# Score groups, chunk maxima and low parts re-placed in a two-stage attention block

## The chip, the cores and the metric

One Trainium2 chip, 8 cores, each with 2 of the 16 batch items and all weights; no traffic between cores. The metric is the device time of the slowest core in microseconds (us).

## The reference

Everything is float32. Per item there are 256 queries of width 128, 16 heads of width 64, and 1601 context rows of width 96:

```python
h = _ln(x, g1, be1)
x = _attn(h, h, Wq1, Wk1, Wv1, Wo1, bo1) + x          # self attention, 256 keys
h = _ln(x, g2, be2)
x = _attn(h, context, Wq2, Wk2, Wv2, Wo2, bo2) + x    # cross attention, 1601 keys
h = _ln(x, g3, be3)
y = h @ Wp + bp
a, gate = (y[..., :FF_HID], y[..., FF_HID:])
x = a * jax.nn.gelu(gate, approximate=False) @ W2 + b2 + x

# _attn: sim = q k^T * scale; attn = softmax(sim); (attn v) @ Wo + bo
```

## The kernel before

Each core runs 16 self steps (2 items x 8 pairs of heads), then 16 cross steps, then the feed-forward. Products are made of float32r terms: each operand is split into a high part and a low part (the value less its high part). In a cross step the 1601 keys are 13 tiles in 7 groups; for each group TensorE makes scores in psA or psB in turn ("S0" to "S6"), ScalarE writes the exponentials twice (XF in float32, XH as the high part), VectorE or GpSimd subtracts to give XL, and TensorE multiplies all of it with the values into psO and psM ("V0" to "V6", two groups behind the scores). The row maximum of the next step is taken beside this: eight small products (chunks 0 to 7) into psS, each reduced by VectorE before the next may write psS. Key products of later steps ("K") also take psA or psB in turn. Each engine runs its instructions in program order, so the place of a chunk in TensorE's order decides what stands behind it when psS isn't free. The last self steps take the eight chunks of cross step 0, the first query and key products of the cross stage, and the accumulation of the last self outputs.

Of the kernel before, what the change touches and what calls it, by code (L numbers as in the profile page):

```python
# [11 lines left out]
P = 128  # L12
# [84 lines left out]
def xattn_block(nc, x, ctxT, ctxN, wq1, wk1, wv1, wo1, wqT2, wkT2, wvT2, wo2, wp, w2,  # L97
# [30 lines left out]
    with es:  # L128
# [167 lines left out]
        def low_done(gg):  # L296

            step, g = divmod(gg, f2.G)
            if g in POOLED:
# [6 lines left out]
        f1.ops = [psB[:, 0:BANK], psB[:, BANK:2 * BANK]]  # L306
# [16 lines left out]
                  (NS, "products"), (NS, "values")]  # L323
        early_max = {place: i for i, place in enumerate(places)}
# [22 lines left out]

        def key_bank(s, j):

            return psS if s == 0 else f2.stbuf[ring_of["keys", s, j] % 2]  # L350
# [105 lines left out]
        def _(pe):  # L456
# [53 lines left out]
            def ring_free(n):  # L510

                if n >= 2:
                    pe.wait_ge(*ring[n - 2])
                elif n == 0:
                    pe.wait_ge(f1.exp_done, 2 * NS + 1)
                else:
                    pe.wait_ge(f1.acc_done, 2 * (NS + f1.L) + 1)
                    pe.wait_ge(f1.ev_rdy, NS + 3)

            def project_k(f, s, j):  # L520
# [5 lines left out]
                if s > 0:  # L526
                    ring_free(ring_of["keys", s, j])
                wH, wL, wE = (wk[a][s % 2] for a in range(3))
# [17 lines left out]
            def max_scores(f, s, c):  # L546

                n = f.C * s + c
                if n:
                    pe.wait_ge(f.s_used, n)  # L550
                if c == 0:
                    pe.wait_ge(f.q_hi, s + 1)
                    if s:
                        pe.wait_ge(f.m_rdy, s)
                        pe.wait_ge(f.q_lo, s + 1)
                    if s >= 3:
                        pe.wait_ge(f.ev_rdy, 2 * (s - 2))
                t, k0 = f.chunks[c]
                pe.wait_ge(f.k_hi, key_count(s, 0) if s and k0 in (0, HALF) else all_keys(s))
                for hh, r in enumerate(own):  # L560
                    last = mm(psS[:, hh * BANK:hh * BANK + SW], qH[slot(f, s)][r, t * P:(t + 1) * P],  # L561
                              K2H[s % 2][r, k0:k0 + SW], start=True, stop=True)
# [97 lines left out]
            def values(f, s, g):  # L660

                gg, par = f.G * s + g, at(s)[3]
                b = gg % 3
                n = len(f.groups[g])
                pe.wait_ge(f.exp_done, 2 * gg + 2)
                if g == 0:
                    if s == 0:
                        pe.wait_ge(f1.o_sb, NS + 2)
                        pe.wait_ge(f.q_lo, 2)
# [6 lines left out]
                def product(v, w, probs, first=False, last=False):  # L676

                    for i, (k, rows) in enumerate(f.groups[g]):
                        for bank, r in ((psO, slice(0, LOW)), (psM, slice(LOW, rows))):
                            done = mm(bank[0:w, :].rearrange("p (h q) -> p h q", h=2), v[r, k, 0:w],  # L680
                                      tile_of(probs, r, i), start=first and g == 0 and i == 0,
                                      stop=last and g == f.G - 1 and i == n - 1)
                    return done

                product(cv[0][par], CT + 1, XH[b], first=True)
                product(cv[1][par], CT, XH[b])
                pe.wait_ge(*low_done(gg))
                product(cv[0][par], CT + 1, XL[b], last=True).then_inc(f.av_done, 1)

            def project_o(f, s, e, hh):  # L690
# [4 lines left out]
                if s == 0 and hh == 0:  # L695
                    pe.wait_ge(ld_o, 16)
                    pe.wait_ge(cst_pool, 1)
                elif hh == 1:
# [4 lines left out]
                for t in range(NT):  # L703
                    c = hh * NQ + t * P
                    last = mm(f.ops[hh][:, t * (D + 1):(t + 1) * (D + 1)], osb[0:w, c:c + P],
# [45 lines left out]
            def self_step(f, s):  # L751
# [3 lines left out]
                if s + 1 < NS:  # L755
# [9 lines left out]
                    if s - 1 in KEYS:  # L765
                        pe.wait_ge(f2.k_lo, KEYS.index(s - 1) + 1)
# [3 lines left out]
                early_maxima(s, "scores")  # L770
                if s >= 2:
# [10 lines left out]
                if s in later_products:  # L782
# [4 lines left out]
                    weight_products(*later_products[s])  # L787
                if s in KEYS:
                    pe.wait_ge(f.m_rdy, s + 2)
                    pe.wait_ge(f.vl_rdy, s + 2)  # L790
                    if s == PREP2 + 1:
                        pe.wait_ge(f2.hT_rdy, 1)
                    if s == FIRSTQ:
                        pe.wait_ge(f2.q_lo, 1)
                    project_k(f2, 0, KEYS.index(s))

            def next_operands(f, s):
# [7 lines left out]
                if s == FIRSTQ:  # L805
                    project_query(f2, 0)
                if s == SECONDQ:
                    project_query(f2, 1)
                if s in (TURNED, PREP2 + 1):
                    pe.wait_ge(f.m_rdy, s + 2)  # L810
                    prepare(*((f, 1) if s == TURNED else (f2, 0)), tbank)
# [10 lines left out]
            def cross_step(f, s):  # L822
# [9 lines left out]
                if s == 0:  # L832
                    project_k(f, 1, 0)
                else:
                    values(f, s - 1, 5)
                maxima("V5")
                score_tiles(f, s, 1)
                if s:
                    values(f, s - 1, 6)
                if more:  # L840
                    project_k(f, s + 1, 1)
                maxima("K1")
                for g in range(2, 6):
# [4 lines left out]
                    values(f, s, g - 2)  # L848
                    maxima("V%d" % (g - 2))
# [90 lines left out]
            project_o(f1, NS - 1, 1, 0)  # L940
            project_o(f1, NS - 1, 1, 1)
# [11 lines left out]
            for hh, bank in enumerate((psM, psO)):  # L953
                project_pair(f2, NS - 1, range(hh * NT, (hh + 1) * NT),
# [18 lines left out]
        def _(act):  # L973
# [53 lines left out]
            def divided(f, s, e):  # L1027
# [3 lines left out]
                for t in range(NT):  # L1031
                    last = nc.scalar.activation(osum[e][:, t, :], f.ops[1][:, t * (D + 1):t * (D + 1) + D], ACT.Copy,
# [48 lines left out]
            def self_step(f, s):  # L1081
# [7 lines left out]
                if s == FIRSTQ:  # L1089
                    q_high(f2, 0, slot(f2, 0))  # L1090
# [4 lines left out]
                if s == TURNED:  # L1095
                    prepare(f, 1, 1, tbank)
                if s == PREP2 + 1:
                    prepare(f2, 0, 0, tbank)
                if s >= 1:
                    o_out(f, s - 1)  # L1100
# [9 lines left out]
            def cross_step(f, s):  # L1110
# [3 lines left out]
                if s == 0:  # L1114
                    key_high(f, 1, 0)
# [64 lines left out]
            divided(f1, NS - 1, 1)  # L1180

            for s in range(NS):
                cross_step(f2, s)
            nc.scalar.activation(warm[:, :], cols[:, 0:1], ACT.Gelu)
# [9 lines left out]
        def _(dve):  # L1194
# [22 lines left out]
            def chunk_max(f, s, c):  # L1217
# [3 lines left out]
                                        halves(psS)[:, :, 0:SW], AX.X, ALU.max).then_inc(f.s_used, 1)  # L1221
# [72 lines left out]
            def self_accumulate(f, s):  # L1294
# [3 lines left out]

                dve.wait_ge(f.op_ps, 2 * (s + f.L) + 3)
                dve.wait_ge(f.ev_rdy, s + 3)  # L1300
                o = psB[:, :].rearrange("p (h c) -> p h c", h=2)[:, :, 0:NT * (D + 1)]
                o = o.rearrange("p h (t d) -> p h t d", t=NT)
                nc.vector.reciprocal(rec[:, :, :], o[:, :, :, D]).then_inc(f.rec_rdy, 1)
                dve.wait_ge(f.rec_rdy, s + 3)
                dve.wait_ge(f.add_done, s + 4)
                for t in range(NT):
                    last = nc.vector.scalar_tensor_tensor(out=xacc[par][:, t, :], in0=o[:, 0, t, 0:D],
                                                          scalar=rec[:, 0, t:t + 1], in1=xacc[par][:, t, :],
                                                          op0=ALU.mult, op1=ALU.add)
                last.then_inc(f.acc_done, 2)  # L1310

            def prepare_stats(f, b):
# [14 lines left out]
                last.then_inc(f.st_rdy, 1)  # L1327
                dve.wait_ge(f.st_rdy, 2 * b + 2)
# [17 lines left out]
            def self_step(f, s):  # L1346
# [4 lines left out]
                if s and normed_in(s - 1):  # L1351
                    prepare_xn(*normed_in(s - 1))
                if s - 1 == TURNED:
                    prepare_low(f, 1, 1)
                if s - 1 == PREP2 + 1:
                    prepare_low(f2, 0, 0)
                if s >= 2:
                    self_accumulate(f, s - 2)
                early_maxima(s, "products")
# [4 lines left out]
                if s == FIRSTQ:  # L1364
                    q_low(f2, 0, slot(f2, 0))
                if s not in POOL_LOW:
                    p_low(f, s)
                if s + 2 < NS:
                    q_low(f, s + 2, slot(f, s + 2))
                if s == SECONDQ:  # L1370
# [12 lines left out]
            def cross_step(f, s):  # L1383
# [19 lines left out]
                if more:  # L1403
                    key_low(f, s + 1, 1)
                maxima(2, 3)
# [20 lines left out]
                cross_low(f, s, 5)  # L1426
# [4 lines left out]
            def last_product(f):  # L1431

                s, par = NS - 1, NB - 1
                join_values(f, s)
# [34 lines left out]
            def ff_stats_of(b):  # L1469
# [10 lines left out]
                dve.wait_ge(ff.st_rdy, 2 * b + 2)  # L1480
                nc.vector.tensor_scalar(ff_ve[:, :], ff_mv[:, :, 1], EPS, None, ALU.add).then_inc(ff.ve_rdy, 1)  # L1481
# [89 lines left out]
        def _(pool):  # L1571
# [53 lines left out]
            def norm_factor(f, b):  # L1625

                pool.wait_ge(f.ve_rdy, b + 1)
# [125 lines left out]

            def cross_step(f, s):
# [14 lines left out]
                if s == f.G + 1:  # L1769
                    ff_split_weights(0)  # L1770
                if s == f.G + 2:
                    ff_split_weights(1)
                cross_low(f, s, 3)
# [122 lines left out]
```

## Time and profile before

| | |
|---|---|
| time, median of 3 runs | 501.22 us (500.31 to 502.12) |
| the profiled execution | 500.62 us, span of its slowest core 498.8 us |
| TensorE matmul busy | 461.7 us, 93% of the span |
| VectorE busy | 343.8 us, 69% |
| ScalarE busy | 332.9 us, 67% |
| GpSimd busy | 325.3 us, 65% |
| DMA | mean 20 GB/s |

Busy times are summed over the span; an engine that is not busy either waits for a semaphore or has no record there. A wait is put down to the line of the instruction that waited and to the instruction that released it. The self stage ends near 137 us, cross steps take about 20 us each until about 480 us, and the feed-forward ends the kernel.

### The profile page before, as it was taken

How to read it: one execution, taken by the hardware profiler on the slowest of the kernel's cores; microseconds unless marked ns; L12 is line 12 of the kernel's file. 1: busy time of each engine (PE TensorE's matmuls, PEld its weight loads, DVE VectorE, ACT ScalarE, POOL GpSimd, SP SyncE). 2: the span in 40 equal slices, each digit the busy share in tenths (PEclk: the TensorE clock that was granted, in tenths of full speed). 3: DMA queues.
4: the chain of work that ended last, by engine and by line, in shares of the span. 5: the costliest groups of instructions: out<-in, count | busy, mean ns of one | idle time of the engine just before them, and what ended most of it. 6: DMA issues, size and time to landing. Idle time of an engine off the chain costs nothing. (4 is left out here: it accounts for less than half of the span.)

```text
span 498.8 us, 11943 instructions; the slowest of 8 cores (493.8 to 498.8 us)
## 1 busy us (share of the span) xinstructions
PE 461.7 (93%) x4738; PEld 390.8 (78%) x4738; DVE 343.8 (69%) x504; ACT 332.9 (67%) x483; POOL 325.3 (65%) x352
## 2 busy tenths in 40 slices
PE   6899998988978998999999999999988998999997
PEld 6789997866767877788788778877777877787886
DVE  3687777773677677777767677776777667776444
ACT  2578886653656676776767677675746776776762
POOL 4459888362747594957779995777857593954651
PEclk9999999997899999999999999999989999999999
DMA  8953004200000000000000000000000000000000
GB/s 183 177 117 55 1 1 108 74 3 0 1 1 1 1 2 1 2 2 3 1 1 1 1 1 3 2 1 1 1 1 1 1 2 1 2 2 1 1 1 22
DMA packets 15794, 9.80 MB, mean 20 GB/s; under 512 B 11260, under 2 KB 14460, under 8 KB 15740
## 3 DMA queue, kind: packets, MB, share of 16 engines
q1 hardware_dynamic: 15308, 8.90, 8.2%
q8 instruction: 39, 0.64, 0.5%
q10 hardware_dynamic: 432, 0.14, 0.1%
q14 instruction: 15, 0.12, 0.1%
HBM read 8.77 MB, written 0.26 MB: 18 GB/s over the span
## 5 line engine op out<-in xcount | busy, mean ns | idle before, releaser
L1703 POOL TENSOR_TENSOR XL<-XF,XH 124x1024 fp32r<-124x1024 f32 x64 | 153.5, 2405 | 42.9 <-ACT XH L1061 40.9
L1220 DVE TENSOR_REDUCE mx<-psS 128x2 f32<-128x804 f32 x128 | 127.3, 994 | 78.4 <-PE psS L561 78.4
L1060 ACT ACTIVATE XF<-psA 124x1024 f32<-124x1024 f32 (+1 forms) x57 | 55.1, 966 | 42.1 <-PE psA L617 42.0
L1060 ACT ACTIVATE XF<-psB 124x1024 f32<-124x1024 f32 (+1 forms) x55 | 53.0, 964 | 35.3 <-PE psB L617 35.2
L680 PE MATMUL psO<-XH,cvH 64*97 64x512 f32 x208 | 67.7, 399 | 0.7 <-DVE osb L1278 0.7
L680 PE MATMUL psM<-XH,cvH 60*97 60x512 f32 (+1 forms) x208 | 67.9, 400 | 0.0
L680 PE MATMUL psO<-XL,cvH 64*97 64x512 f32 x208 | 66.1, 391 | 1.0 <-POOL XL L1703 1.0
L680 PE MATMUL psM<-XL,cvH 60*97 60x512 f32 (+1 forms) x208 | 66.3, 392 | 0.0
L680 PE MATMUL psM<-XH,cvL 60*96 60x512 f32 (+1 forms) x208 | 66.2, 392 | 0.0
L680 PE MATMUL psO<-XH,cvL 64*96 64x512 f32 x208 | 66.1, 391 | 0.0
L1751 POOL TENSOR_TENSOR xacc<-osum,xacc 128x256 f32<-128x256 f32 x30 | 29.5, 982 | 55.0 <-issue 49.3
L1266 DVE TENSOR_TENSOR XL<-XF,XH 124x1024 fp32r<-124x1024 f32 (+1 forms) x48 | 57.2, 1220 | 8.3 <-ACT XH L1061 8.3
L561 PE MATMUL psS<-K2H,qH 64*128 64x402 f32 x256 | 49.8, 378 | 14.0 <-DVE mx L1220 10.4
L1061 ACT ACTIVATE XH<-psA 124x1024 fp32r<-124x1024 f32 (+1 forms) x57 | 54.8, 962 | 0.0
L1061 ACT ACTIVATE XH<-psB 124x1024 fp32r<-124x1024 f32 (+1 forms) x55 | 52.8, 960 | 0.0
L561 PEld LDWEIGHTS psS<-K2H,qH 64*128 64x128 f32 x256 | 24.9, 186 | 30.3 <-DVE mx L1220 21.7
L680 PEld LDWEIGHTS psO<-XL,cvH 64*97 64x97 f32 x208 | 32.8, 158 | 12.3 <-POOL XL L1703 1.9
L680 PEld LDWEIGHTS psO<-XH,cvL 64*96 64x96 f32 x208 | 33.1, 159 | 10.5
L680 PEld LDWEIGHTS psM<-XH,cvL 60*96 60x96 f32 (+1 forms) x208 | 33.1, 159 | 2.1
L680 PEld LDWEIGHTS psM<-XL,cvH 60*97 60x97 f32 (+1 forms) x208 | 32.8, 158 | 2.4
L680 PEld LDWEIGHTS psO<-XH,cvH 64*97 64x97 f32 x208 | 30.1, 160 | 3.6 <-ACT XH L1061 0.8
L680 PEld LDWEIGHTS psM<-XH,cvH 60*97 60x97 f32 (+1 forms) x208 | 30.3, 161 | 0.1
(249 smaller groups left out, 1253.4 us busy)
## 6 DMA issues: line engine op xcount, KB each, us to landing
c_in<-in_ctxN SPq DMA_DIRECT2D x2, 558.0 KB
wvo<-in_wo SPq DMA_DIRECT2D x1, 512.0 KB, 12.2
raw_a<-in_wo SPq DMA_DIRECT2D x2, 256.0 KB, 7.1
raw_b<-in_wqT SPq DMA_DIRECT2D x2, 256.0 KB, 5.5
raw_b<-in_wkT SPq DMA_DIRECT2D x4, 128.0 KB, 3.7
raw_b<-in_wkT SPq DMA_DIRECT2D x8, 64.0 KB, 3.6
wqk<-in_wp SPq DMA_DIRECT2D x1, 512.0 KB, 5.3
cA_in<-in_ctxT SPq DMA_DIRECT2D x2, 200.5 KB
```

Of the source, the lines that this page charges most:

```text
L561: last = mm(psS[:, hh * BANK:hh * BANK + SW], qH[slot(f, s)][r, t * P:(t + 1) * P], K2H[s % 2][r, k0:k0 + SW], start=True, stop=True)
L680: done = mm(bank[0:w, :].rearrange("p (h q) -> p h q", h=2), v[r, k, 0:w], tile_of(probs, r, i), start=first and g == 0 and i == 0, stop=l ...
L1060: nc.scalar.activation(group_of(XF[b], g), src, ACT.Exp).then_inc(f.exp_done, 1)
L1061: nc.scalar.activation(group_of(XH[b], g), src, ACT.Exp).then_inc(f.exp_done, 1)
L1220: nc.vector.tensor_reduce(mx[:, :, :].rearrange("p (h t) c -> p h t c", h=2)[:, :, c % NT, c // NT], halves(psS)[:, :, 0:SW], AX.X, ALU.ma ...
L1266: nc.vector.tensor_tensor(lo, full, f32(hi), ALU.subtract).then_inc(f.pl_rdy, 1)
L1703: nc.gpsimd.tensor_tensor(lo, full, f32(hi), ALU.subtract).then_inc(f.pp_rdy, 1)
L1751: nc.gpsimd.tensor_tensor(xacc[par][:, :, :], osum[hh][:, :, :], xacc[par][:, :, :], ALU.add).then_inc(f.add_done, 1)
```

## The change

The order in a cross step and the split of the low parts:

```diff
-        maxima_at = {"V5": 0, "K1": 1, "V0": 2, "S3": 3, "V1": 4, "V2": 5, "S5": 6, "V3": 7}
+        maxima_at = {"S1": 0, "V5": 1, "K1": 2, "V0": 3, "V1": 4, "S4": 5, "V2": 6, "S5": 7}
-        POOLED, OWN = (0, 1, 3, 4), (2, 5, 6)      # low parts of GpSimd, of VectorE
+        POOLED, OWN = (0, 1, 4), (2, 3, 5, 6)
...
# TensorE, cross_step
                 score_tiles(f, s, 0)
                 if s == 0:
+                    project_o(f1, NS - 1, 1, 0)
+                    project_o(f1, NS - 1, 1, 1)
                     project_k(f, 1, 0)
-                else:
+                score_tiles(f, s, 1)
+                maxima("S1")
+                if s:
                     values(f, s - 1, 5)
-                maxima("V5")
-                score_tiles(f, s, 1)
-                if s:
+                    maxima("V5")
                     values(f, s - 1, 6)
                 if more:
                     project_k(f, s + 1, 1)
+                if s == 0:
+                    maxima("V5")
                 maxima("K1")
                 for g in range(2, 6):
                     score_tiles(f, s, g)
                     maxima("S%d" % g)
...
-                    values(f, s, g - 2)
-                    maxima("V%d" % (g - 2))
+                    values_high(f, s, g - 2)
+                    if g < 4:
+                        maxima("V%d" % (g - 2))
+                    values_low(f, s, g - 2)
+                    if g >= 4:
+                        maxima("V%d" % (g - 2))
...
# VectorE, cross_step
                 if s == 0:
                     key_low(f, 1, 0)
-                maxima(0)
+                maxima(0, 1)
                 if s >= 1:
                     join_values(f, s - 1)
-                maxima(1)
+                maxima(2)
+                if more:
+                    key_low(f, s + 1, 1)
...
-                if more:
-                    key_low(f, s + 1, 1)
-                maxima(2, 3)
+                maxima(3)
                 cross_low(f, s, 2)
...
                 maxima(4, 5)
-                if s == 2:
-                    prepare_low(f, 1, 1)
-                if s == PREPF + 2:
-                    ff_turned(0)
+                cross_low(f, s, 3)
                 maxima(6, 7)
                 if more:
                     join_max(f, s + 1)
+                cross_low(f, s, 5)
+                if more:
                     max_rows(f, s + 1)
                 if s + 2 < NS:
                     key_low(f, s + 2, 0)
                 if more and s >= 1:
                     denominators(f, s - 1)
-                cross_low(f, s, 5)
                 cross_low(f, s, 6)
```

The banks of the eight early chunks of cross step 0 and of its first keys, and of the last self projection:

```diff
-        f1.ops = [psB[:, 0:BANK], psB[:, BANK:2 * BANK]]
+        ops = [[psB[:, 0:BANK], psB[:, BANK:2 * BANK]], [psM[:, :], psO[:, :]]]   # [1]: last self step
+        FREE_A = 3
+        def max_bank(s, c):
+            return psA if s == 0 and c >= FREE_A and (c - FREE_A) % 2 == 0 else psS
         def key_bank(s, j):
-            return psS if s == 0 else f2.stbuf[ring_of["keys", s, j] % 2]
+            return psB if s == 0 else f2.stbuf[ring_of["keys", s, j] % 2]
...
# max_scores: what a chunk waits for
-                if n:
+                if s or 0 < c < FREE_A:
                     pe.wait_ge(f.s_used, n)
+                elif c > FREE_A:
+                    pe.wait_ge(f.s_used, n - 1)
+                elif c == FREE_A:
+                    pe.wait_ge(f1.exp_done, 2 * NS + 1)
...
# TensorE, between the stages
                 self_step(f1, s)
+            early_maxima(NS, "products")
             project_o(f1, NS - 2, 0, 0)
             project_o(f1, NS - 2, 0, 1)
-            early_maxima(NS, "products")
+            early_maxima(NS, "values")
             self_values(f1, NS - 1, 1, 0)
-            early_maxima(NS, "values")
             self_values(f1, NS - 1, 1, 1)
...
-            project_o(f1, NS - 1, 1, 0)
-            project_o(f1, NS - 1, 1, 1)
             turn_max(f2, 0)
...
# VectorE, between the stages (self_accumulate is split into self_reciprocal and self_add)
-            self_accumulate(f1, NS - 2)
+            self_add(f1, NS - 3)
             early_maxima(NS, "products")
+            self_reciprocal(f1, NS - 2)
             early_maxima(NS, "values")
             join_max(f2, 0)
             max_rows(f2, 0)
+            self_add(f1, NS - 2)
             self_accumulate(f1, NS - 1)
```

The small vector work: two additions of EPS and two subtractions that give low parts of the turned, normed rows (128x256) are now GpSimd's instead of VectorE's. At the end ScalarE copies psO to osb in two halves, and VectorE adds psM to each half:

```diff
+            def turned_low(f, b, par):
...
+                nc.gpsimd.tensor_tensor(kT[1][par][:, :], hT[par][:, :], f32(kT[0][par][:, :]),
+                                        ALU.subtract).then_inc(f.kl_rdy, 1)
...
# ScalarE, behind the last cross step
+            for hh in range(2):
+                c = slice(hh * NQ, (hh + 1) * NQ)
+                nc.scalar.activation(osb[0:CT + 1, c], psO[0:CT + 1, c], ACT.Copy).then_inc(f2.o_sb, 1)
...
# VectorE, last_product
-                join_values(f, s)
+                for hh in range(2):
+                    dve.wait_ge(f.o_sb, NS + hh)
+                    c = slice(hh * NQ, (hh + 1) * NQ)
+                    nc.vector.tensor_tensor(osb[0:w, c], psM[0:w, c], osb[0:w, c], ALU.add).then_inc(f.o_sum, 1)
```

## Rows read from the trace of the kernel before

**Rows 1.** Busy time by stretch; x is instructions, PEclk the granted clock.

```profile
core 4: us, PE busy (x) PEld busy (x) DVE busy (x) ACT busy (x) POOL busy (x), PEclk, DMA share, GB/s
...
122.00:128.00 6.00, 4.82 (x36) 4.31 (x36) 1.90 (x2) 3.01 (x4) 4.05 (x5) 0.50 0.01 3
...
134.00:140.00 6.00, 4.13 (x44) 3.00 (x42) 5.53 (x8) 3.31 (x4) 5.53 (x5) 1.00 0.00 0
```

**Rows 2.** Waits of TensorE's matmuls, 180 to 460 us: total, times, longest.

```profile
PE psS L561 <- DVE mx L1220: 5.9, 12, 1.9
PE psO L680 <- POOL XL L1703: 1.0, 2, 0.8
```

**Rows 3.** Part 5 of the page: busy, mean ns | idle before, releaser.

```profile
L1703 POOL TENSOR_TENSOR XL<-XF,XH 124x1024 fp32r<-124x1024 f32 x64 | 153.5, 2405 | 42.9 <-ACT XH L1061 40.9
L1220 DVE TENSOR_REDUCE mx<-psS 128x2 f32<-128x804 f32 x128 | 127.3, 994 | 78.4 <-PE psS L561 78.4
...
L1266 DVE TENSOR_TENSOR XL<-XF,XH 124x1024 fp32r<-124x1024 f32 (+1 forms) x48 | 57.2, 1220 | 8.3 <-ACT XH L1061 8.3
```

More of the change, by code:

```diff
@@ L515, in ring_free @@
                     pe.wait_ge(f1.exp_done, 2 * NS + 1)
+                    pe.wait_ge(f2.s_used, f2.C)
                 else:
-                    pe.wait_ge(f1.acc_done, 2 * (NS + f1.L) + 1)
-                    pe.wait_ge(f1.ev_rdy, NS + 3)
+                    pe.wait_ge(f1.acc_done, 2 * (NS + f1.L) - 1)
+                    pe.wait_ge(f1.ev_rdy, NS + 2)
             def project_k(f, s, j):
@@ L527, in project_k @@
                     ring_free(ring_of["keys", s, j])
+                else:
+                    pe.wait_ge(f1.acc_done, 2 * (KEYS[j] - 2 + f1.L) + 3)
+                    pe.wait_ge(f1.ev_rdy, KEYS[j] + 2)
                 wH, wL, wE = (wk[a][s % 2] for a in range(3))
@@ L560, in max_scores @@
                 for hh, r in enumerate(own):
-                    last = mm(psS[:, hh * BANK:hh * BANK + SW], qH[slot(f, s)][r, t * P:(t + 1) * P],
+                    last = mm(max_bank(s, c)[:, hh * BANK:hh * BANK + SW], qH[slot(f, s)][r, t * P:(t + 1) * P],
                               K2H[s % 2][r, k0:k0 + SW], start=True, stop=True)
@@ L667, in values @@
                     if s == 0:
-                        pe.wait_ge(f1.o_sb, NS + 2)
-                        pe.wait_ge(f.q_lo, 2)
+                        pe.wait_ge(f1.acc_done, 2 * (NS + f1.L) + 1)
+                        pe.wait_ge(f1.ev_rdy, NS + 3)
                     else:
@@ L674, in values, with values_low, value_product @@
                         pe.wait_ge(f.cv_rdy, s // NP + 1)
[L676 to L686, printed above, removed]
-                pe.wait_ge(*low_done(gg))
-                product(cv[0][par], CT + 1, XL[b], last=True).then_inc(f.av_done, 1)
+                value_product(f, g, cv[0][par], CT + 1, XH[gg % 3], first=True)
+                value_product(f, g, cv[1][par], CT, XH[gg % 3])
+            def values_low(f, s, g):
+                gg, par = f.G * s + g, at(s)[3]
+                pe.wait_ge(*low_done(gg))
+                value_product(f, g, cv[0][par], CT + 1, XL[gg % 3], last=True).then_inc(f.av_done, 1)
+            def value_product(f, g, v, w, probs, first=False, last=False):
+                n = len(f.groups[g])
+                for i, (k, rows) in enumerate(f.groups[g]):
+                    for bank, r in ((psO, slice(0, LOW)), (psM, slice(LOW, rows))):
+                        done = mm(bank[0:w, :].rearrange("p (h q) -> p h q", h=2), v[r, k, 0:w],
+                                  tile_of(probs, r, i), start=first and g == 0 and i == 0,
+                                  stop=last and g == f.G - 1 and i == n - 1)
+                return done
+            def values(f, s, g):
+                values_high(f, s, g)
+                values_low(f, s, g)
             def project_o(f, s, e, hh):
@@ L697, in project_o @@
                     pe.wait_ge(cst_pool, 1)
+                elif s == NS - 1:
+                    pe.wait_ge(f2.q_hi, 2)
+                    pe.wait_ge(f2.q_lo, 2)
                 elif hh == 1:
@@ L704, in project_o @@
                     c = hh * NQ + t * P
-                    last = mm(f.ops[hh][:, t * (D + 1):(t + 1) * (D + 1)], osb[0:w, c:c + P],
+                    last = mm(ops[s == NS - 1][hh][:, t * (D + 1):(t + 1) * (D + 1)], osb[0:w, c:c + P],
                               wvo[0][0:w, 2 * p + hh, :], start=True, stop=True)
@@ L770, in self_step @@
                 early_maxima(s, "scores")
+                if s - 1 in KEYS:
+                    pe.wait_ge(f2.k_lo, KEYS.index(s - 1) + 1)
                 if s >= 2:
@@ L787, in self_step @@
                     weight_products(*later_products[s])
-                if s in KEYS:
[L789 to L794, printed above, removed]
+                if s == PREP2 + 1:
+                    pe.wait_ge(f.m_rdy, s + 2)
+                    prepare(f2, 0, tbank)
+                if s == FIRSTQ:
+                    project_query(f2, 0)
+                if s in KEYS:
                     project_k(f2, 0, KEYS.index(s))
@@ L804, in next_operands @@
                     project_q(f, s + 2, slot(f, s + 2), (s + 2) // NP % 2)
-                if s == FIRSTQ:
-                    project_query(f2, 0)
                 if s == SECONDQ:
                     project_query(f2, 1)
-                if s in (TURNED, PREP2 + 1):
+                if s == TURNED:
                     pe.wait_ge(f.m_rdy, s + 2)
-                    prepare(*((f, 1) if s == TURNED else (f2, 0)), tbank)
+                    prepare(f, 1, tbank)
             def early_maxima(s, place):
@@ L953, in _ @@
             for hh, bank in enumerate((psM, psO)):
+                pe.wait_ge(f2.o_sum, NS + 1)
                 project_pair(f2, NS - 1, range(hh * NT, (hh + 1) * NT),
@@ L1031, in divided @@
                 for t in range(NT):
-                    last = nc.scalar.activation(osum[e][:, t, :], f.ops[1][:, t * (D + 1):t * (D + 1) + D], ACT.Copy,
+                    last = nc.scalar.activation(osum[e][:, t, :], ops[s == NS - 1][1][:, t * (D + 1):t * (D + 1) + D], ACT.Copy,
                                                 scale=rec[:, 1, t:t + 1])
@@ L1096, in self_step @@
                     prepare(f, 1, 1, tbank)
+                if s >= 1:
+                    o_out(f, s - 1)
                 if s == PREP2 + 1:
                     prepare(f2, 0, 0, tbank)
-                if s >= 1:
-                    o_out(f, s - 1)
+                if s == FIRSTQ:
+                    q_high(f2, 0, slot(f2, 0))
                 if s in later_products:
@@ L1114, in cross_step @@
                 if s == 0:
+                    divided(f1, NS - 1, 1)
                     key_high(f, 1, 0)
@@ L1179, in _ @@
             o_out(f1, NS - 1)
-            divided(f1, NS - 1, 1)
             for s in range(NS):
                 cross_step(f2, s)
+            act.wait_ge(f2.av_done, f2.G * NS)
+            act.wait_ge(f2.op_ps, NS - 1)
+            for hh in range(2):
+                c = slice(hh * NQ, (hh + 1) * NQ)
+                nc.scalar.activation(osb[0:CT + 1, c], psO[0:CT + 1, c], ACT.Copy).then_inc(f2.o_sb, 1)
             nc.scalar.activation(warm[:, :], cols[:, 0:1], ACT.Gelu)
@@ L1220, in chunk_max @@
                 nc.vector.tensor_reduce(mx[:, :, :].rearrange("p (h t) c -> p h t c", h=2)[:, :, c % NT, c // NT],
-                                        halves(psS)[:, :, 0:SW], AX.X, ALU.max).then_inc(f.s_used, 1)
+                                        halves(max_bank(s, c))[:, :, 0:SW], AX.X, ALU.max).then_inc(f.s_used, 1)
             def join_max(f, s):
@@ L1292, in denominators, with self_reciprocal, self_add @@
                                          "p (k d) -> p k d", d=D + 1)[:, :, D]).then_inc(f.rec_rdy, 1)
-            def self_accumulate(f, s):
+            def self_reciprocal(f, s):
+                dve.wait_ge(f.op_ps, 2 * (s + f.L) + 3)
+                dve.wait_ge(f.ev_rdy, s + 3)
+                dve.wait_ge(f.acc_done, 2 * (s + f.L) + 1)
+                if s < NS - 1:
+                    o = psB[:, :].rearrange("p (h c) -> p h c", h=2)[:, :, 0:NT * (D + 1)]
+                    last = nc.vector.reciprocal(rec[:, :, :], o.rearrange("p h (t d) -> p h t d", t=NT)[:, :, :, D])
+                else:
+                    for hh in range(2):
+                        last = nc.vector.reciprocal(rec[:, hh, :], ops[1][hh][:, 0:NT * (D + 1)].rearrange(
+                            "p (t d) -> p t d", t=NT)[:, :, D])
+                last.then_inc(f.rec_rdy, 1)
+            def self_add(f, s):
                 par = s // NP % 2
                 dve.wait_ge(f.xi, s // NP + 1)
[L1299 to L1303, printed above, removed]
                 dve.wait_ge(f.rec_rdy, s + 3)
@@ L1306, in self_accumulate @@
                 for t in range(NT):
-                    last = nc.vector.scalar_tensor_tensor(out=xacc[par][:, t, :], in0=o[:, 0, t, 0:D],
+                    last = nc.vector.scalar_tensor_tensor(out=xacc[par][:, t, :],
+                                                          in0=ops[s == NS - 1][0][:, t * (D + 1):t * (D + 1) + D],
                                                           scalar=rec[:, 0, t:t + 1], in1=xacc[par][:, t, :],
@@ L1310, in self_accumulate @@
                 last.then_inc(f.acc_done, 2)
+            def self_accumulate(f, s):
+                self_reciprocal(f, s)
+                self_add(f, s)
             def prepare_stats(f, b):
@@ L1327, in prepare_stats @@
                 last.then_inc(f.st_rdy, 1)
+                if (f.n, b) == (2, 1):
+                    return
                 dve.wait_ge(f.st_rdy, 2 * b + 2)
@@ L1350, in self_step @@
                 early_maxima(s, "scores")
-                if s and normed_in(s - 1):
-                    prepare_xn(*normed_in(s - 1))
+                if s == TURNED:
+                    prepare_xn(f, 1)
                 if s - 1 == TURNED:
                     prepare_low(f, 1, 1)
+                if s == NS - 1:
+                    self_reciprocal(f, s - 2)
+                elif s >= 2:
+                    self_accumulate(f, s - 2)
+                early_maxima(s, "products")
                 if s - 1 == PREP2 + 1:
                     prepare_low(f2, 0, 0)
-                if s >= 2:
-                    self_accumulate(f, s - 2)
-                early_maxima(s, "products")
                 if s + 1 < NS:
@@ L1363, in self_step @@
                 early_maxima(s, "values")
-                if s == FIRSTQ:
-                    q_low(f2, 0, slot(f2, 0))
+                if s == PREP2 + 1:
+                    prepare_xn(f2, 0)
                 if s not in POOL_LOW:
@@ L1369, in self_step @@
                     q_low(f, s + 2, slot(f, s + 2))
+                if s == FIRSTQ:
+                    q_low(f2, 0, slot(f2, 0))
                 if s == SECONDQ:
@@ L1433, in last_product @@
                 s, par = NS - 1, NB - 1
-                join_values(f, s)
+                w = f.DV + 1
+                for hh in range(2):
+                    dve.wait_ge(f.o_sb, NS + hh)
+                    c = slice(hh * NQ, (hh + 1) * NQ)
+                    nc.vector.tensor_tensor(osb[0:w, c], psM[0:w, c], osb[0:w, c], ALU.add).then_inc(f.o_sum, 1)
                 ff_product(0, 0)
@@ L1625, in norm_factor @@
             def norm_factor(f, b):
+                if (f.n, b) == (2, 1):
+                    pool.wait_ge(f.st_rdy, 2 * b + 2)
+                    nc.gpsimd.tensor_scalar(ve[:, :], mv[:, :, 1], EPS, None, ALU.add).then_inc(f.ve_rdy, 1)
                 pool.wait_ge(f.ve_rdy, b + 1)
@@ L1752, in add_products, with ff_turned_low @@
                                             ALU.add).then_inc(f.add_done, 1)
+            def turned_low(f, b, par):
+                pool.wait_ge(f.hT_rdy, b + 1)
+                pool.sem_inc(pool_on, 1)
+                pool.wait_ge(f.kh_rdy, b + 1)
+                nc.gpsimd.tensor_tensor(kT[1][par][:, :], hT[par][:, :], f32(kT[0][par][:, :]),
+                                        ALU.subtract).then_inc(f.kl_rdy, 1)
+            def ff_turned_low(b):
+                pool.wait_ge(ff.hh_rdy, b + 1)
+                pool.sem_inc(pool_on, 1)
+                pool.wait_ge(ff.h_rdy, b + 1)
+                nc.gpsimd.tensor_tensor(ff_hT[1][b][:, :], ff_h[:, :], f32(ff_hT[0][b][:, :]),
+                                        ALU.subtract).then_inc(ff.hT_rdy, 1)
             def cross_step(f, s):
@@ L1768, in cross_step @@
                     stage_q(f, s + 2)
[L1769 to L1773, printed above, removed]
                 if s == PREPC:
@@ L1776, in cross_step @@
                 cross_low(f, s, 4)
+                if s == 0:
+                    norm_factor(f, 1)
+                if s == 2:
+                    turned_low(f, 1, 1)
+                if s == PREPF + 2:
+                    ff_turned_low(0)
                 if s < PREPC:
@@ L1780, in cross_step @@
                     split_values(f, 1, s + 1)
-                if s == 0:
-                    norm_factor(f, 1)
+                if s == PREPC + 1:
+                    ff_split_weights(0)
+                if s == PREPC + 2:
+                    ff_split_weights(1)
                 if s == PREPF:
@@ L1806, in ff_norm_factor @@
             def ff_norm_factor(b):
+                if b == 0:
+                    pool.wait_ge(ff.st_rdy, 2)
+                    nc.gpsimd.tensor_scalar(ff_ve[:, :], ff_mv[:, :, 1], EPS, None, ALU.add).then_inc(ff.ve_rdy, 1)
                 pool.wait_ge(ff.ve_rdy, b + 1)
```

10 lines of the change are left out of this document (1 added, 9 removed).

## Prediction

> TensorE bounds the kernel: its matmuls are busy for 461.7 of 498.8 us, and the change leaves that work whole. What it can win is idle time of TensorE, 37 us in all.
>
> In the cross stage, 180 to 460 us, matmuls waited 5.9 us for a chunk's reduction to free psS and 1.0 us for a GpSimd low part [rows 2]. Spreading the chunks takes away the short gap at S3, and the second score group right behind the first gives ScalarE its work earlier, so that the third group waits less for psA. Against this stands a new order on VectorE: low part 3 (1.22 us) now lies between chunks 5 and 6, each reduction takes 0.99 us [rows 3], and only one score group stands between chunks 6 and 7, so TensorE may wait some 0.9 us at chunk 7 in each step where the reductions run behind. GpSimd loses 16 low parts of 2.4 us and VectorE takes them at 1.22 us, 20 us more on an engine busy for 69% of the span; neither is the bound. I count the cross stage as a win of 2 us: most of the 5.9 and 1.0 us recovered, over half of it given back at chunk 7.
>
> Between the stages TensorE was busy for only 4.13 of 6 us at 134 to 140 us, while VectorE was busy for 5.53 [rows 1]. A second bank for the chunks and the last accumulation moved behind them should give back 2 us. In 122 to 128 us the granted clock was 0.50, that is 1.2 GHz [rows 1]; I count nothing for it, though denser work there could win some us more. The end wins about 0.4 us from halves on two engines.
>
> Sum: 501.2 - 2 - 2 - 0.4 = 496.8 us.
>
> The strongest way to slower: the wait at chunk 7 comes whole in all 15 steps, 0.9 x 15 = 13.5 us, against some 9 us recovered, which ends near 505 us.
>
> I predict 496.8 us, range 488 to 503 us; faster by over 0.3% 0.66, within 0.3% 0.15, slower by over 0.3% 0.19.

## The result and the profile after

The kernel after takes 486.97 us (485.46 to 488.70, 4 runs) against 500.76 us (500.12 to 502.12, 4 runs) for the kernel before: the ratio is 0.9722, 95% interval 0.9677 to 0.9768. The profiled execution's slowest core has a span of 486.1 us. The page after, head and parts 1 and 5 (busy and mean ns of one | idle before, releaser):

```profile
span 486.1 us, 11932 instructions; the slowest of 8 cores (481.0 to 486.1 us)
## 1 busy us (share of the span) xinstructions
PE 459.5 (95%) x4738; PEld 393.0 (81%) x4738; DVE 348.2 (72%) x517; ACT 333.9 (69%) x485; POOL 294.9 (61%) x340
...
L1251 DVE TENSOR_REDUCE mx<-psS 128x2 f32<-128x804 f32 x125 | 124.2, 994 | 56.7 <-PE psS L574 55.3
L1759 POOL TENSOR_TENSOR XL<-XF,XH 124x1024 fp32r<-124x1024 f32 x48 | 116.6, 2430 | 68.3 <-ACT XH L1088 68.1
L1297 DVE TENSOR_TENSOR XL<-XF,XH 124x1024 fp32r<-124x1024 f32 x64 | 76.0, 1188 | 7.2 <-ACT XH L1088 7.2
```

TensorE's busy time is 459.5 us against 461.7, with the same 4738 matmuls, so about 10 of the 12.7 us of span are idle time that TensorE no longer has, and 2.2 us are busy time. GpSimd lost the 16 low parts that VectorE took [rows 3]. Against [rows 2], 180 to 460 us, TensorE's waits after:

```profile
PE psS L574 <- DVE mx L1251: 8.0, 13, 0.7
PE psS L738 <- DVE mR L1277: 0.8, 1, 0.8
PE psO L700 <- DVE osb L1309: 0.7, 1, 0.7
```

By this row alone the change failed: the wait for a chunk's reduction grew from 5.9 to 8.0 us, with 13 waits of at most 0.7 us where 12 of at most 1.9 us had been. The list before has more rows than [rows 2] shows:

```profile
PE psB L617 <- ACT XH L1061: 1.4, 6, 0.3
PE psA L617 <- ACT XH L1061: 1.4, 6, 0.3
PE psB L617 <- DVE K2L L1205: 1.0, 1, 1.0
```

These and the 1.0 us for a GpSimd low part are gone after, so the whole list falls from 11.5 to 9.5 us, still far less than the gain. Where the time went is seen step by step. The start of a step is TensorE's product that turns the row maxima (mneg, one in each cross step); these are read from TensorE's rows in the order of time, and the table has the distances in us. Runs 1 to 6 are the experiments below.

| | before, core 3 | after, core 3 | run 2, small work alone, core 2 | run 6, hand-over alone, core 2 | run 3, after with small work back, core 4 | run 5, after with both back, core 3 | run 4, after with low part 3 back, core 7 |
|---|---|---|---|---|---|---|---|
| start of the first cross step | 118.8 | 116.2 | 117.5 | 114.8 | 113.7 | 115.8 | 114.9 |
| step 0 | 22.88 | 21.57 | 20.94 | 23.40 | 22.61 | 21.34 | 21.13 |
| step 1 | 22.51 | 21.64 | 22.44 | 22.46 | 21.64 | 21.19 | 21.18 |
| step 2 | 23.85 | 22.35 | 22.28 | 23.80 | 22.73 | 22.37 | 21.94 |
| step 4, a common one | 21.74 | 21.70 | 21.77 | 21.76 | 21.67 | 21.20 | 21.18 |
| step 9 | 22.78 | 21.69 | 22.81 | 22.78 | 21.67 | 21.23 | 21.20 |
| step 10 | 25.05 | 22.01 | 21.98 | 25.02 | 22.22 | 21.81 | 21.56 |
| step 11 | 22.61 | 21.81 | 22.56 | 22.60 | 21.81 | 21.33 | 21.35 |
| step 12 | 23.85 | 22.38 | 22.31 | 23.84 | 22.72 | 22.37 | 21.91 |
| steps 0 to 14 together | 337.9 | 327.1 | 329.8 | 338.3 | 329.0 | 321.3 | 319.9 |

On core 3, the cross steps gave 10.8 us and all ahead of them 2.6 us; last of all, from step 15 to the end, 1.3 us were lost. Each step takes about 22 us. The common step changed little (21.74 to about 21.65 us). Six steps, 0, 1, 2, 10, 11 and 12, took 140.75 us before and 131.76 after: 9.0 of the 10.8 us. Of the others, step 9 gave 1.1 us and step 14 0.9, step 7 lost 0.8, and the rest gave 0.6 together. In step 9 of the kernel before, a GpSimd weight split of 2.56 us stood ahead of low part 3, and TensorE waited 0.8 us for a low part; after the change the split has another place and this wait is gone.

### The profile page after: what moved, and what is told of

It is laid out like the page before. It is cut to its first block and busy times, and to the rows that moved or that the text cites. A ratio compares the mean times of both kernels' runs of the same rounds, so it can differ in the third digit from the quotient of the medians.

```text
span 486.1 us, 11932 instructions; the slowest of 8 cores (481.0 to 486.1 us)
## 1 busy us (share of the span) xinstructions
PE 459.5 (95%) x4738; PEld 393.0 (81%) x4738; DVE 348.2 (72%) x517; ACT 333.9 (69%) x485; POOL 294.9 (61%) x340
## 5 line engine op out<-in xcount | busy, mean ns | idle before, releaser
L1251 DVE TENSOR_REDUCE mx<-psS 128x2 f32<-128x804 f32 x125 | 124.2, 994 | 56.7 <-PE psS L574 55.3
L1759 POOL TENSOR_TENSOR XL<-XF,XH 124x1024 fp32r<-124x1024 f32 x48 | 116.6, 2430 | 68.3 <-ACT XH L1088 68.1
L1297 DVE TENSOR_TENSOR XL<-XF,XH 124x1024 fp32r<-124x1024 f32 x64 | 76.0, 1188 | 7.2 <-ACT XH L1088 7.2
L574 PE MATMUL psS<-K2H,qH 64*128 64x402 f32 x250 | 47.4, 366 | 11.0 <-DVE mx L1251 10.7
L1807 POOL TENSOR_TENSOR xacc<-osum,xacc 128x256 f32<-128x256 f32 x30 | 23.3, 778 | 46.9 <-issue 41.6
L574 PEld LDWEIGHTS psS<-K2H,qH 64*128 64x128 f32 x250 | 24.3, 185 | 22.9 <-DVE mx L1251 18.8
```

The lines of the kernel that those rows point to most:

```text
L574: last = mm(max_bank(s, c)[:, hh * BANK:hh * BANK + SW], qH[slot(f, s)][r, t * P:(t + 1) * P], K2H[s % 2][r, k0:k0 + SW], start=True, stop ...
L1251: nc.vector.tensor_reduce(mx[:, :, :].rearrange("p (h t) c -> p h t c", h=2)[:, :, c % NT, c // NT], halves(max_bank(s, c))[:, :, 0:SW], A ...
L1297: nc.vector.tensor_tensor(lo, full, f32(hi), ALU.subtract).then_inc(f.pl_rdy, 1)
L1759: nc.gpsimd.tensor_tensor(lo, full, f32(hi), ALU.subtract).then_inc(f.pp_rdy, 1)
L1807: nc.gpsimd.tensor_tensor(xacc[par][:, :, :], osum[hh][:, :, :], xacc[par][:, :, :], ALU.add).then_inc(f.add_done, 1)
```

## What held the long steps

In exactly these six steps of the kernel before, VectorE had a small operation that took far longer than it takes elsewhere. Its rows in step 10, core 3 (start, us, engine, line, operation, [idle before, releaser]):

```profile
354.97 1.00 DVE L1220 TENSOR_REDUCE mx<-psS 128x2 f32<-128x804 f32 x1 [0.55 <-PE psS L561]
355.88 1.22 DVE L1266 TENSOR_TENSOR XL<-XF,XH 124x1024 fp32r<-124x1024 f32 x1
357.01 0.48 DVE L1473 BATCH_NORM_STATS2 ff_stats<-xacc 128x6 f32<-128x128 f32 x2
357.64 0.25 DVE L1478 BATCH_NORM_AGGREGATE ff_mv<-ff_stats 128x2 f32<-128x6 f32 x2
357.92 1.86 DVE L1481 TENSOR_SCALAR ff_ve<-ff_mv 128x2 f32<-128x2 f32 x1
359.70 0.98 DVE L1220 TENSOR_REDUCE mx<-psS 128x2 f32<-128x804 f32 x1
```

and GpSimd's beside them:

```profile
355.95 1.47 POOL L1601 TENSOR_TENSOR wstL<-w2raw,wstH 128x128 fp32r<-128x128 f32 x1 [0.18 <-POOL wstH L1575]
357.38 4.71 POOL L1703 TENSOR_TENSOR XL<-XF,XH 124x1024 fp32r<-124x1024 f32 x2
```

The addition of EPS to 128x2 values took 1.86 us; the same operation on the same shape takes 0.17 us at 4.58 and at 483.87 us. GpSimd's row holds two low parts, 2.4 us each; the first began at 357.38 and so ended near 359.7, and the addition ended at 359.78. It didn't work for 1.86 us, it was held until GpSimd was done. The chunk's reduction behind it came at 359.70, and TensorE's chunk waited (waits of TensorE, same core, 341.7 to 366.8 us):

```profile
PE psS L561 <- DVE mx L1220: 1.9, 1, 1.9
```

This wait explains 1.9 us, but step 10 was 3.1 us longer than it is without the stall (21.96 us in run 1 below). The rest is the granted clock, which fell behind the wait. Same core, busy by stretch:

```profile
core 3: us, PE busy (x) PEld busy (x) DVE busy (x) ACT busy (x) POOL busy (x), PEclk, DMA share, GB/s
358.00:361.00 3.00, 1.10 (x10) 0.59 (x8) 2.68 (x2) 1.42 (x2) 3.00 (x2) 1.00 0.00 0
361.00:365.00 4.00, 4.00 (x32) 3.29 (x32) 2.00 (x2) 1.94 (x2) 2.58 (x4) 0.57 0.00 0
365.00:366.70 1.70, 1.70 (x24) 1.59 (x20) 1.17 (x2) 0.29 (x1) 0.00 (x0) 1.00 0.03 10
```

For 3.5 us of the four from 361 to 365 us the clock was at its lower level, 1.2 GHz, and a group of score products took 0.63 us and not 0.41. This time counts as busy: TensorE was busy for 22.8 us in step 10 and for 21.3 in the common step 4, with as many matmuls. All eight cores of this trace show such a fall in step 10. Run 6, which keeps the stall, shows it on all eight too; none of the six other traces shows it there on any core. In step 0 the same stall was followed by such a fall on cores 2 and 7 only.

The other five on this core: 1.86 us for the other EPS addition (step 0; 0.17 elsewhere), 1.94 and 1.93 us for the two normings of xn (steps 1 and 11; 0.60 to 1.08 elsewhere), 2.30 us each for the two subtractions of 128x256 (steps 2 and 12; 0.41 elsewhere). Each ran beside a GpSimd low part. In steps 1 and 11 it was not a chunk that came late: VectorE makes the low part of the next keys (K2L) behind the norming, and TensorE waited 1.0 us for it. The new order makes K2L ahead of the norming, which then takes 0.71 us. The subtraction in step 2 is the plainest, VectorE first, then GpSimd:

```profile
182.98 2.30 DVE L1343 TENSOR_TENSOR kTL<-hT,kTH 128x256 fp32r<-128x256 f32 x1
```

```profile
182.59 2.40 POOL L1703 TENSOR_TENSOR XL<-XF,XH 124x1024 fp32r<-124x1024 f32 x1 [0.40 <-ACT XH L1061]
```

182.59 and 2.40 give 184.99, when the low part is done; the subtraction ends at 185.28, 0.29 us later. It works the other way too: wstL above, a GpSimd operation of 0.46 us elsewhere, took 1.47 us because VectorE's low part (355.88, 1.22 us) was on. The reductions from psS, which overlap GpSimd all the time, keep 0.99 us in the mean.

The Trainium skill, "SBUF — State Buffer", section "Who interferes with whom", says that VectorE and GpSimd share one pair of ports as an exclusive lock for a whole instruction. By that section a VectorE operation with two inputs in SBUF needs it against a GpSimd operation that reads SBUF, and so does one such as tensor_scalar in its two-port mode, but never tensor_reduce. The rows agree: 1.86 and 2.30 us against 0.17 and 0.41, and 0.99 us for the reductions.

In the kernel after, step 10 of VectorE and then GpSimd:

```profile
348.11 0.47 DVE L1526 BATCH_NORM_STATS2 ff_stats<-xacc 128x6 f32<-128x128 f32 x2
348.73 0.25 DVE L1531 BATCH_NORM_AGGREGATE ff_mv<-ff_stats 128x2 f32<-128x6 f32 x2
348.89 0.97 DVE L1251 TENSOR_REDUCE mx<-psS 128x2 f32<-128x804 f32 x1
```

```profile
352.02 2.75 POOL L1759 TENSOR_TENSOR XL<-XF,XH 124x1024 fp32r<-124x1024 f32 x1 [1.76 <-ACT XH L1088]
354.73 0.22 POOL L1885 TENSOR_SCALAR ff_ve<-ff_mv 128x2 f32<-128x2 f32 x1
```

The reduction follows the statistics at once, and the addition is GpSimd's, 0.22 us.

## The experiments

**Run 1: the two EPS additions alone, on the kernel before**

```diff
# VectorE, prepare_stats and ff_stats_of
+                if (f.n, b) == (2, 1):
+                    return
...
-                dve.wait_ge(ff.st_rdy, 2 * b + 2)
-                nc.vector.tensor_scalar(ff_ve[:, :], ff_mv[:, :, 1], EPS, None, ALU.add).then_inc(ff.ve_rdy, 1)
# GpSimd, norm_factor and ff_norm_factor
+                    nc.gpsimd.tensor_scalar(ff_ve[:, :], ff_mv[:, :, 1], EPS, None, ALU.add).then_inc(ff.ve_rdy, 1)
```

> The kernel before with one thing moved: the two EPS additions (128x2) of the second item's norm and of the first feed-forward norm run on GpSimd, not on VectorE. Theory A (VectorE and GpSimd shut each other out): in the trace before, each of these 0.17 us additions took 1.86 us and ended with the GpSimd low part that ran beside it, and the chunk maxima behind them came late. Then cross step 0 falls from 22.9 us to about 22 and step 10 from 25.05 us to about 22.5, and the time falls by 2 to 4 us, to about 497.5 us. Theory B (the new places of the chunks and the low parts bring the gain): only 0.34 us of work leaves VectorE, so the time stays within 0.5 us of before, at 500.5 us.

496.38 us beside 501.46; ratio 0.9894 (0.9853 to 0.9936). Moving 0.34 us of work gave about 5 us. Step 10 fell from 25.05 to 21.96 us on every core, and no core's clock falls there any more. Step 0 fell from 22.9 to 20.92 us on core 1, the one core with the full clock in it, and took 22.0 to 23.1 us on the others, whose granted clock was low for a part of it. The rest stayed to 0.1 us. Theory A holds for both steps; it had put the gain too low, as it had no term for the clock.

**Run 2: all four small operations, on the kernel before**

```diff
# VectorE, cross_step (besides run 1)
-                if s == 2:
-                    prepare_low(f, 1, 1)
-                if s == PREPF + 2:
-                    ff_turned(0)
# GpSimd, behind cross_low(f, s, 4)
+                if s == 2:
+                    turned_low(f, 1, 1)
+                if s == PREPF + 2:
+                    ff_turned_low(0)
```

> As the run before, and the two subtractions of 128x256 (low part of the normed, turned rows; 0.41 us of work, 2.30 us each in the trace before) also on GpSimd: the whole small vector work of the change, alone. Theory A: steps 0, 2, 10 and 12 lose their excess over the common 21.74 us but for the transposes (steps 2 and 12 from 23.85 to about 22.5), and the time falls by 5 to 7 us, to about 495 us, which is half of the change's 13.8 us. Theory B: 1 us at most, 500 us.

491.76 us beside 501.46; ratio 0.9807 (0.9778 to 0.9837), more than theory A had said. Steps 2 and 12 fell by 1.5 us each, step 10 by 3.1; steps 1 and 11, whose norming stayed on VectorE beside a low part, kept 22.44 and 22.56 us. The four operations had been held for 7.2 us more than they take alone, and taking them off VectorE gave 9.7 us.

**Run 3: the kernel after, small work back on VectorE**

```diff
# VectorE, cross_step of the kernel after (and the EPS additions as before)
                 maxima(4, 5)
+                if s == 2:
+                    prepare_low(f, 1, 1)
+                if s == PREPF + 2:
+                    ff_turned(0)
                 cross_low(f, s, 3)
```

> The kernel after with the same four small operations put back on VectorE, each where it stood in its order before; the new order of groups, chunks and low parts and the work between the stages stay. Theory A: up to four stalls of 1.7 to 1.9 us come back, the time rises by 3 to 6 us, to about 491.5 us. Theory B: the order carries the gain, 487 to 488 us.

488.95 us beside 501.46; ratio 0.9749 (0.9719 to 0.9778), not told apart from the 0.9722 of the kernel after. Theory A's stalls didn't come back: the additions took 0.17 us each and the subtractions 0.41. VectorE's row on core 4 in step 10, then GpSimd's:

```profile
347.90 0.17 DVE L1536 TENSOR_SCALAR ff_ve<-ff_mv 128x2 f32<-128x2 f32 x1
```

```profile
346.07 1.85 POOL L1678 TENSOR_TENSOR wkE<-w2raw,wkE 32x128 fp32r<-32x128 f32 x2
348.22 0.29 POOL L1632 CAST wstH<-w2raw 128x128 fp32r<-128x128 f32 x1 [0.29 <-POOL wkE L1678]
```

No low part is near. So the new order avoids the stalls too, without moving the operations: two cures for one illness, and they don't add.

**Run 4: the kernel after, low part 3 back on GpSimd**

```diff
-        POOLED, OWN = (0, 1, 4), (2, 3, 5, 6)
+        POOLED, OWN = (0, 1, 3, 4), (2, 5, 6)
# VectorE
                 maxima(4, 5)
-                cross_low(f, s, 3)
# GpSimd
+                cross_low(f, s, 3)
                 cross_low(f, s, 4)
```

> The kernel after with low part 3 on GpSimd again (four of seven, as before), all else as after. Theory A: a common step keeps its 21.65 us or so, since TensorE's wait of 0.6 us at chunk 7 goes and little comes in its place; but GpSimd's 2.4 us operations are 16 more, so more VectorE operations with two inputs in SBUF meet one, and the time is 487 to 490 us. Theory B2 (the prediction's): low part 3 on VectorE costs a wait at chunk 7 in each step, so without it the kernel is faster by up to 0.6 x 15 = 9 us, 478 to 484 us.

480.92 us beside 501.46; ratio 0.9576 (0.9538 to 0.9615): 6 us faster than the kernel after. So this part of the change costs time. A common step falls from 21.65 to 21.18 us. TensorE around chunk 7 in the kernel after, core 3:

```profile
220.90 0.41 PE L630 MATMUL psA<-mR,ones 64*124 64x256 f32 x4
221.94 0.45 PE L574 MATMUL psS<-K2H,qH 64*128 64x402 f32 x2 [0.63 <-DVE mx L1251]
```

and VectorE there:

```profile
218.86 1.00 DVE L1251 TENSOR_REDUCE mx<-psS 128x2 f32<-128x804 f32 x1 [0.62 <-PE psS L574]
219.77 1.21 DVE L1297 TENSOR_TENSOR XL<-XF,XH 124x1024 fp32r<-124x1024 f32 x1
220.90 0.99 DVE L1251 TENSOR_REDUCE mx<-psS 128x2 f32<-128x804 f32 x1
```

The same place in run 4, core 7:

```profile
217.75 0.40 PE L630 MATMUL psA<-mR,ones 64*124 64x256 f32 x4
218.30 0.45 PE L574 MATMUL psS<-K2H,qH 64*128 64x402 f32 x2
```

The chunk comes 1.04 us behind the last score product in the kernel after and 0.55 us in run 4, 0.49 us less, as much as the step's 0.47. Waits of TensorE, 170 to 450 us, in run 4:

```profile
PE psO L700 <- DVE osb L1309: 0.7, 1, 0.7
PE psS L574 <- DVE mx L1251: 0.6, 4, 0.2
PE psO L700 <- POOL XL L1758: 0.2, 1, 0.2
```

0.6 us for chunks where the kernel after has 8.0 in the same stretch of time. The small work is GpSimd's in this run, and it is now the one that is held: its EPS addition in step 10 took 1.22 us against 0.22, beside VectorE's low part (core 3, GpSimd, then VectorE). Nothing urgent stands behind it.

```profile
350.22 1.22 POOL L1885 TENSOR_SCALAR ff_ve<-ff_mv 128x2 f32<-128x2 f32 x1
```

```profile
350.13 1.23 DVE L1297 TENSOR_TENSOR XL<-XF,XH 124x1024 fp32r<-124x1024 f32 x1 [0.16 <-ACT XH L1088]
```

**Run 5: the edits of runs 3 and 4 together, on the kernel after**

```diff
-        POOLED, OWN = (0, 1, 4), (2, 3, 5, 6)
+        POOLED, OWN = (0, 1, 3, 4), (2, 5, 6)
...
# VectorE
                 maxima(4, 5)
-                cross_low(f, s, 3)
+                if s == 2:
+                    prepare_low(f, 1, 1)
+                if s == PREPF + 2:
+                    ff_turned(0)
                 maxima(6, 7)
```

> The kernel after with both: low part 3 on GpSimd (480.9 us with that alone) and the four small operations on VectorE (489.0 us with that alone). In the run with the small operations alone on VectorE their stalls did not come back (0.17 and 0.41 us each), which theory A did not say. Theory A2: a stall needs a GpSimd low part running beside the operation, and in the kernel after low part 3 had left GpSimd. With it back, the additions take about 1.9 us and the subtractions about 2.3 us again, the steps 0, 2, 10 and 12 grow by up to 1.5 us each, and the time is 482 to 487 us, likeliest 484.5. Rival: the stall hung on something else that the new order changed; then the operations keep 0.17 and 0.41 us with low part 3 on GpSimd, and the time is 481 to 483 us.

481.48 us beside 503.00; ratio 0.9581 (0.9540 to 0.9622), the same as run 4. A2 half fell: the additions kept 0.17 us, as they now came behind GpSimd's short operations and ahead of the low parts. The subtractions took 1.22 and 1.21 us, neither 0.41 nor 2.3. VectorE in step 2 on core 6:

```profile
176.25 1.00 DVE L1251 TENSOR_REDUCE mx<-psS 128x2 f32<-128x804 f32 x1 [1.33 <-PE psS L574]
177.17 1.22 DVE L1388 TENSOR_TENSOR kTL<-hT,kTH 128x256 fp32r<-128x256 f32 x1
178.31 0.98 DVE L1251 TENSOR_REDUCE mx<-psS 128x2 f32<-128x804 f32 x1
```

GpSimd's two low parts there last from 175.70 to 180.63 us: the operation came late in the first and so was held for less. Steps 2 and 12 are 0.4 us longer than in run 4 (22.37 to about 21.93), which is too little to show in the time.

**Run 6: the hand-over alone, on the kernel before**

The edit is the change's second diff and its counterparts on ScalarE and VectorE; cross steps, small work and end stay as before:

```diff
+        ops = [[psB[:, 0:BANK], psB[:, BANK:2 * BANK]], [psM[:, :], psO[:, :]]]
+            return psA if s == 0 and c >= FREE_A and (c - FREE_A) % 2 == 0 else psS
-            return psS if s == 0 else f2.stbuf[ring_of["keys", s, j] % 2]
+            return psB if s == 0 else f2.stbuf[ring_of["keys", s, j] % 2]
...
-            project_o(f1, NS - 1, 1, 0)
-            project_o(f1, NS - 1, 1, 1)
             turn_max(f2, 0)
```

> The kernel before with only the work around the end of the self stage as after (banks of the early chunks, of the first keys and of the last self output, the places of the first query, the split accumulation); cross steps, low parts (four on GpSimd), small operations and the end as before. By the traces of before and after the last self steps and the hand-over are 2.8 us shorter on a core, 3.5 us where the clock stays granted in full. If that is all it does, the time is 497 to 498.5 us, with the cross steps of before (21.74 us the common one, 25.05 us step 10) and the three stalls of 1.9 to 2.3 us in place. If the hand-over carries more of the gain than that, it shows as less than 496 us.

498.06 us beside 503.00; ratio 0.9909 (0.9877 to 0.9941). The first cross step starts at 113.5 to 116.5 us, the common cross step keeps 21.74 us, and step 10 takes 25.0 to 25.5. Step 0 took 23.4 us on core 2, which had the full clock in it, so it is 0.5 us longer than before: the last self output products (8 more matmuls) now lie in it. On the others, where the granted clock fell, it took 24.1 to 25.5 us. The gain is partly a matter of which cores meet a low clock: in the profiled executions the slowest core's span fell by 3.0 us (498.8 to 495.8), the median core's by 1.0 (495.9 to 494.9).

## Why the prediction was wrong

The prediction said 496.8 us and the kernel takes 487.0, 9.8 us less. Nearly all of this miss lies in the cross steps, which gave 10.8 us on core 3 where 2 had been counted.

**The measured main cause is the new order in the cross steps.** Four kernels lead from before to after, with ratios to the kernel before: only the hand-over between the stages changed, 0.9909; with the new order in the cross steps and the new end as well, low part 3 still on GpSimd and the small operations (two additions of EPS, two subtractions of 128x256) still on VectorE, 0.9581; with the small operations on GpSimd, 0.9576; with low part 3 on VectorE, the kernel after, 0.9722. In us of 501: -4.6, -16.4, -0.3, +7.3 (the intervals of the ratios reach 1.6 to 2.3 us to either side).

Between the first two of these kernels, cross steps 0 to 14 fell from 338.3 to 321.3 us, 17.0 us (on cores 2 and 3 of their runs). Steps 0, 1, 2, 10, 11 and 12 hold 10.7 us of this, the nine others 6.3 us (1.6 of it in step 9, where a GpSimd weight split had stood ahead of low part 3).

In those six steps of the kernel before, a small VectorE operation was held behind a GpSimd low part: an EPS addition on 128x2 values took 1.86 us and not 0.17, a subtraction of 128x256 took 2.30 us and not 0.41, and a norming 1.94 us and not 0.6 to 1.1. The chunk reductions behind the additions and subtractions, and the key low part behind the normings, came late for TensorE. In step 10 TensorE waited 1.9 us, and behind this wait its granted clock fell to 1.2 GHz for 3.5 us on all eight cores, which cost another 1.5 us of longer matmuls. In the new order the small operations meet no low part or only its end, and TensorE's wait and the low clock are gone. Moving the four operations to GpSimd in the kernel before, and nothing else, cures the same steps but 1 and 11, the low clock of step 10 included: 491.8 us against 501.5. This is why the two parts don't add: in the new order that move is worth 0.05%, within the intervals of both runs.

- **TensorE is the bound and only its idle time can be won: right for the most part.** The matmuls are the same 4738, and about 10 of 12.7 us were idle time. But TensorE's busy time fell too, from 461.7 to 459.5 us: matmuls at the low clock count as busy, 1.5 us of them in step 10 alone.
- **The gain of the cross stage, 2 us: wrong, 10.8 us on core 3.** This is the step that failed. The prediction took its sum from waits on chunk reductions added over 280 us (5.9 us) and from common steps, and for common steps it was about right: 21.74 to 21.65 us. It had no term for the six longer steps, nor for the small vector work, though the diff named it. Even its own 5.9 us held the sign: on core 3, where the row is 5.5 us, three waits of 1.9, 1.3 and 1.3 us in steps 10, 2 and 12, each behind a held operation, make 4.5 of them. The new order took these away, the 1.0 us for a key low part and the 1.5 us of low clock with them. It called VectorE "neither the bound" by its busy share of 69%. That share counted a held operation as busy, so the stalls looked like work.
- **A wait at chunk 7 because low part 3 stands ahead of it on VectorE: right in place and kind.** It was put at some 0.9 us in a step and, in all, at over half of what was recovered, near 5 us. TensorE waited 0.6 us in every step. With low part 3 put back on GpSimd the kernel took 480.9 us and the chunk came 0.49 us sooner in a common step: the cost is 6 to 7 us, the largest loss in the change.
- **The rival, that this wait outweighs the gain and ends near 505 us: wrong.** The wait did come in every step, but it cost 0.5 us and not 0.9, and the recovered side was 16 us and not 9.
- **The hand-over, 2 us: right in kind, its size is not sharp.** Alone it gave 498.1 us against 503.0. By the profiled executions of these two kernels the slowest core gained 3.0 us and the median core 1.0. In the kernel after, the first cross step starts 2.6 us sooner on core 3.
- **The clock in the hand-over, nothing counted: right to leave out as a gain, but it became a loss.** On core 5 after, around the hand-over (busy by stretch; PEclk is the granted clock):

```profile
core 5: us, PE busy (x) PEld busy (x) DVE busy (x) ACT busy (x) POOL busy (x), PEclk, DMA share, GB/s
108.00:114.00 6.00, 4.74 (x28) 3.45 (x28) 4.41 (x6) 1.08 (x3) 3.11 (x2) 0.92 0.00 0
114.00:120.00 6.00, 6.00 (x35) 4.99 (x33) 2.28 (x6) 1.22 (x3) 0.73 (x1) 0.52 0.00 0
...
126.00:132.00 6.00, 5.17 (x48) 4.63 (x50) 3.85 (x5) 2.38 (x3) 5.47 (x8) 0.72 0.00 0
```

  0.52 is near 1.2 GHz. In the stretch in which the fall began TensorE was busy for 4.74 of 6 us. Before the change, five of eight cores kept the full clock from 100 to 136 us; after it, none did. On cores 0, 1, 2 and 5, where it fell twice, cross step 0 took 23.9 to 24.3 us, against 21.6 on cores 3 and 4. What the prediction didn't look for is the clock inside the cross steps: the fall in step 10, which the change took away.
- **The end, 0.4 us from halves on two engines: not seen.** TensorE's products of the last output waited 0.36 us after, 0.60 before, but ScalarE's table load (1.28 us) now comes behind its copies and holds its work on the first feed-forward product, and the reciprocals follow 1.7 us behind the products' start, against 1.2 before. From the last turned maxima to the end the kernel takes 40.1 us against 38.8 on core 3; step 14 ahead of it is 0.9 us shorter (20.81 against 21.71), so that 0.4 us are lost together there. By the medians of eight cores it is 39.75 us against 39.0, and nothing is lost or won together. No run takes this end by itself.

One part of the sum stays unsplit: the new order changed the places of chunks, of the second score group, of VectorE's norming and of GpSimd's weight splits together, and no run takes them one by one.

## What to carry to other kernels

Before adding up waits over a long stretch, list the length of each repeated step: equal work with unequal lengths points to what the average hides, here six steps that held 9.0 of 10.8 us. Look at the granted clock in the long ones, as a low clock hides in busy time. Then look for an instruction that takes ten times what it takes elsewhere, and at what the engine beside it does at its end. VectorE work that a matmul waits for should not stand behind a small SBUF operation that may meet a long GpSimd one: move it, or move its place. And test the parts of a bundled change in the new kernel: here one of them cost 6 us, and another was worth nothing there though it gave 9.7 us alone.

## What the runs showed of the hardware

- An addition on 128x2 values on VectorE was held for 1.7 us by a GpSimd subtraction that had begun 0.5 us earlier; the profile counts this as busy time of VectorE. GpSimd is held in the same way beside a VectorE low part: 1.47 us against 0.46, and 1.22 against 0.22. Reductions from PSUM showed nothing of it (0.99 us in the mean, before and after).
- One instruction in a bad place cost more than its stall: the EPS addition of step 10 was held for 1.7 us, and the step was 3.1 us longer. TensorE waited 1.9 us in one piece; 0.1 to 1.2 us after it had gone on, its granted clock fell from 2.4 to 1.2 GHz for 3.5 us, on all eight cores. With the addition moved off VectorE neither the wait nor the fall was there. Waits of 1.3 us in steps 2 and 12 were not followed by a fall on any core.
- In the kernel after, the granted clock was 0.52 in a stretch of the hand-over behind one in which TensorE had been busy for 4.74 of 6 us, and where it fell twice step 0 cost 2.4 us more; the denser hand-over did not keep the clock up.
